# Load order, zero products and first up-projections at the start of a vision tower with experts, and the first expert tile's buffer

## Chip, cores and metric

One core of one Trainium2 chip. The metric is device time in microseconds (us) of one execution; lower is better. fp32 throughout; where a name says "split", an operand is held as two rounded parts (a high and a low one) whose products are summed.

## The reference

```python
x = einsum(patches(input), patch_w) + patch_b        # 64 images, 64 tokens of 192
x = layernorm(x, ln_g, ln_b) + sinusoidal_pe
def ff(y): return gelu(y @ ff1_w + ff1_b) @ ff2_w + ff2_b    # 192 -> 768 -> 192
h = window_attention(ff(x)) + x                      # 12 heads
h = ff(h) + h
h = layernorm(h + grouped_attention(h))              # W_qkv, W_proj, W_gp, alpha
scores = softmax(h @ gate_w.T); top 2 of 16 experts per token
y = sum over chosen experts: (silu(h w1) * (h w3)) w2 * score
z = (silu(h sw1) * (h sw3)) sw2                      # shared expert
out = layernorm(h + y + z)
```

## The kernel before

The 4096 tokens run as 8 tiles (NT) of 512 (TT), each of four blocks of 128 (BPT). Every engine has its own program in `build`, written out by hand; they meet only through semaphores. A `Signal` counts the items of a buffer: `done(t)` is the count at which item t is there, `recycled(t)` the one at which its buffer is free again. PSUM is `PS`, eight banks of 512 columns.

Embedding. SyncE loads the patch weights, tile 0's patches in two halves, the constants, tile 1's patches and then, in a loop, tile t's patches when `em_mm` says that tile t-2's products are done. TensorE runs `embed_mm(t)` (24 products of 192 columns, which the trace shows as 48 passes) and from tile 2 on `embed_tr(t-2)`, eight transposes (16 passes). VectorE's `embed_norm` takes the products out of PSUM and normalises them, GpSimd scales and shifts them (`em_tok`), ScalarE's `embed_xt` copies the transposes into `XT` (`em_xt`). Products of even tiles use banks 0 and 1, of odd tiles 2 and 3; turns of even tiles banks 6 and 7, of odd tiles 4 and 5. ScalarE first issues 18 DMAs for the weights of the next stages (`EARLY`), then the exponential of alpha, on which VectorE's program waits.

Between embedding and feed-forward, TensorE turns the second attention's weights (`pm_turned`), turns tile 6 (`embed_tr(last - 1)`), makes the merged products `wproj2` and `wgp` from ScalarE's copies of the turned weights (`pm_made`, banks 0 and 1), runs `up(0)` and `up(1)`, turns tile 7 and then alternates `up(n + 2)` and `down(n)` over 48 chunks (six per tile). `up` is five passes of 512 columns into bank 6, 7, 4 or 5 (`up_bank`), `down` five more into banks 0 and 1 or 2 and 3. Between them ScalarE takes gelu twice and VectorE the low part (`ff_low`). The high and low parts of the first layer (`ff1_high`, `ff1_low`) and second layer (`w2_high`, `w2_low`) are made on ScalarE and VectorE among the embedding tiles.

Experts. 79 tiles of 128 rows (`ET`). VectorE's step j splits the rows of tile j+1 (`ex_low_rows`), multiplies the hidden of tile j (`ex_hidden`), scales the rows of tile j-1 into one of two buffers `ey` (`ex_rows`, which waits on `e_added`) and splits the weights of tile j+2. GpSimd adds `ey` to the rows in DRAM with an indirect DMA (`ex_add`), after `ex_landed` has seen the add two tiles back land and has raised `e_added`. Ahead of all this GpSimd waits for the last store of the shared expert's rows (`s_acc`), which ScalarE issues.

Of the kernel before, what the change touches and what calls it, by code (L numbers as in the profile page):

```python
# [29 lines left out]
ALU = mybir.AluOpType  # L30
# [142 lines left out]
def build(nc, d, out):  # L173
# [4 lines left out]
    with ExitStack() as ctx:  # L178
# [222 lines left out]
        em_chain = sem("embed_chain")  # L401
# [61 lines left out]
        EARLY = 18  # L463
# [84 lines left out]

        FIRST, SECOND = 0, 1
# [35 lines left out]
        def _(sp):  # L585
# [92 lines left out]
        def _(pe):  # L678
            for s in (em_mm, em_tr, ffs[0]["up"], ffs[0]["down"], ffs[1]["up"], ffs[1]["down"], w_fill, w_s, w_tr, w_pv, w_ot,
                      g_fill, g_a, g_gt, g_grp, g_wt, g_z, g_tr, g_lg, s_tr, s_up, s_dn,  # L680
                      e_tr, e_h1, e_h3, e_ht, e_y):
                s.start(pe)
            pe.wait_ge(patch_w_in, 16)
# [14 lines left out]
            def embed_tr(t, b):  # L698
                pe.wait_ge(em_tok.sem, em_tok.done(t))
                pe.wait_ge(em_xt.sem, em_xt.recycled(t))  # L700
                for j in range(BPT):
                    pe.transpose(PS[:, 6 - 2 * b, P * j:P * j + P], xw[:, b, j, 0:DM], ident)
                    tr = pe.transpose(PS[0:DT, 7 - 2 * b, P * j:P * j + P], xw[:, b, j, DM:D], ident)
# [8 lines left out]

            pe.wait_ge(early_in, 16 * EARLY)
            pe.wait_ge(gp_zero, 3)
            pe.wait_ge(em_raw.sem, em_raw.done(last - 1))
            for s, cols in enumerate((slice(2 * D, 2 * D + DM), slice(2 * D + DM, 3 * D), slice(0, DM),
                                      slice(2 * DM, 2 * DM + DT))):
                n, bank, at = KROWS[s % 2], s // 2, D * (s % 2)
                pe.transpose(PS[0:n, bank, at:at + P], wqkv2[:, 0, cols], ident)
                pe.transpose(PS[0:n, bank, at + P:at + D], wqkv2[0:DT, 1, cols], ident[0:DT, 0:DT])  # L720
            pe.transpose(PS[:, 0, 2 * D:2 * D + P], rows5[:, 3, 0:DM], ident)
            pe.transpose(PS[0:DT, 1, 2 * D:2 * D + P], rows5[:, 3, DM:D], ident).then_inc(pm_turned, 1)
            embed_tr(last - 1, 0)

            pe.wait_ge(pm_copied, 1)
            for part in range(3):
                o = PS[:, part // 2, GROUP_COLS * (part % 2):GROUP_COLS * (part % 2) + GROUP_COLS]
                for k in range(2):
                    n = KROWS[k]
                    left = (turned_b[0:n, k, :] if part == 2 else turned_w[0:n, k, P * part:P * part + P])  # L730
                    pe.matmul(o[:, 0:D], left, wproj2[0:n, k, :], start=k == 0, stop=k == 1)
                for k in range(2):
                    n = KROWS[k]
                    left = (turned_b[0:n, 2 + k, :] if part == 2 else turned_w[0:n, 2 + k, P * part:P * part + P])
                    mm = pe.matmul(o[:, D:GROUP_COLS], left, wgp[0:n, k, :], start=k == 0, stop=k == 1)
            mm.then_inc(pm_made, 1)

# [3 lines left out]
            def ff_parts(s):  # L741
# [26 lines left out]
                return up, down  # L768

# [1668 lines left out]
```

## Time and profile before

| | us |
|---|---|
| median of 3 runs (1278.61 to 1281.49) | 1280.14 |
| the profiled execution | 1281.54 |
| its span | 1279.7 |
| TensorE busy in it | 1192.9 |
| VectorE / ScalarE / GpSimd busy | 752.5 / 606.5 / 551.7 |

Times count from the start of the span. Around the span lie 1.84 us. A row of the timeline gives start, duration, engine, line, operation, result and operands, how many, and in brackets the idle time of the engine ahead of it with what ended it. PE is TensorE, PEld its weight loads, DVE VectorE, ACT ScalarE, POOL GpSimd, SP SyncE; a q behind the name is the engine's queue, where DMAs are issued. The granted clock of TensorE is a share of 2.4 GHz.

### The profile page before, as it was taken

To read this page: it belongs to the slowest core of one execution; us is meant where nothing else is said; L and a number is where in the kernel's file an instruction comes from. 1 tells how busy PE (TensorE), PEld (TensorE's weight loads), DVE (VectorE), ACT (ScalarE), POOL (GpSimd) and SP (SyncE) were. 2 spreads that over 40 slices of the span, in tenths; PEclk is the share of its full clock that TensorE was granted. 3 is DMA by queue.
4 is the path that set the end of the run, shared out by engine and by line. 5 is a ranking of instruction groups with operands and counts; after the bars stand their busy time and mean duration, and the time that the engine had idled before them with its cause. 6 is when DMAs were issued, how large, how long until landed. Compare 5 with 4: busy or idle time off the path is not lost.

```text
span 1279.7 us, 23726 instructions
## 1 busy us (share of the span) xinstructions
PE 1192.9 (93%) x7582; PEld 971.1 (76%) x7582; DVE 752.5 (59%) x1658; ACT 606.5 (47%) x994; POOL 551.7 (43%) x413
## 2 busy tenths in 40 slices
PE   5989999899999999999889999999899999999980
PEld 5987888666666888888778888887677777777760
DVE  2692555666674665767635322233677777777755
ACT  0124555455555555544453222223566666666643
POOL 0443335587883336132034676000466555654530
PEclk9997999999999999999899999999999999999995
DMA  9491000000003000000000645413333333333326
GB/s 296 159 276 55 1 1 1 1 1 2 0 1 92 1 1 1 2 1 1 1 1 13 226 169 157 134 56 151 67 54 52 51 54 51 53 53 51 54 26 200
DMA packets 68787, 82.16 MB, mean 64 GB/s; under 512 B 17088, under 2 KB 62944, under 8 KB 65632
## 3 DMA queue, kind: packets, MB, share of 16 engines
q1 hardware_dynamic: 51600, 63.34, 16.1%
q0 software_dynamic: 14624, 14.36, 7.5%
q10 hardware_dynamic: 2480, 3.30, 1.0%
q8 instruction: 60, 0.98, 0.3%
q14 instruction: 23, 0.19, 0.0%
HBM read 52.46 MB, written 28.51 MB: 63 GB/s over the span
## 4 chain that ended last, share of the span: by engine, by line
PE 60%; DMA 7%; issue 6%; DVE 6%; POOL 2%; ACT 1%; DVEq 0%; POOLq 0%; ACTq 0%
PE PS L1118 10%; PE PS L1209 7%; DMA acc_rows<-mem 6%; PE PS L1129 6%; PE PS L749 4%; PE PS L1193 4%; PE PS L761 3%; PE PS L1183 2%; PE PS L1186 2%; PE PS L1182 2%; PE PS L1202 2%; PE PS L784 2%; PE PS L833 2%; PE PS L764 2%; PE PS L812 2%
## 5 line engine op out<-in xcount | busy, mean ns | idle before, releaser
L2334 POOL DMA_INDIRECT acc_rows<-mem x79 | 186.7, 2363 | 266.3 <-DMA acc_rows<-mem 153.2
L1118 PE MATMUL PS<-rows_split,shared_split 128*128 128x512 f32 x640 | 162.3, 402 | 0.0
L2011 DVE TENSOR_TENSOR ex_weights<-mem,ex_weights 128x1536 fp32r<-128x1536 f32 x79 | 139.0, 1759 | 30.9 <-ACT ex_weights L1479 30.9
L1658 DVE TENSOR_TENSOR ff_inner<-mem,ff_inner 128x512 fp32r<-128x512 f32 x96 | 79.1, 824 | 107.2 <-ACT ff_inner L1305 107.1
L1118 PEld LDWEIGHTS PS<-rows_split,shared_split 128*128 128x128 f32 x640 | 118.4, 188 | 21.6
L749 PE MATMUL PS<-x_split,ff_split 128*128 128x512 f32 x480 | 130.0, 401 | 1.2 <-issue 1.2
L1209 PE MATMUL PS<-mem 128*128 x632 | 123.8, 339 | 0.8 <-ACT mem L1521 0.8
L1479 ACT CAST ex_weights<-mem 128x1536 fp32r x79 | 116.7, 1477 | 14.7 <-issue 4.5
L1209 PEld LDWEIGHTS PS<-mem 128*128 128x128 f32 x632 | 100.5, 189 | 29.3 <-issue 29.3
L1300 ACT ACTIVATE mem<-PS,mem 128x512 f32<-128x512 f32 x96 | 66.2, 690 | 96.7 <-PE PS L749 93.7
L749 PEld LDWEIGHTS PS<-x_split,ff_split 128*128 128x128 f32 x480 | 90.9, 191 | 23.2 <-issue 1.8
L1129 PE MATMUL PS<-mem 128*128 128x192 f32 x512 | 93.3, 327 | 5.1 <-POOL mem L2292 5.1
L1497 ACT ACTIVATE mem<-PS 128x512 f32<-128x512 f32 x64 | 38.3, 599 | 122.2 <-PE PS L1118 122.1
L1129 PEld LDWEIGHTS PS<-mem 128*128 128x128 f32 x512 | 85.6, 189 | 11.0 <-POOL mem L2292 6.6
L1999 DVE TENSOR_TENSOR mem<-mem,PS 128x512 f32<-128x512 f32 x48 | 33.0, 688 | 98.9 <-PE PS L1118 92.5
L2066 DVE TENSOR_TENSOR mem<-mem,PS 128x512 f32<-128x512 f32 x79 | 54.3, 687 | 54.2 <-ACT mem L1526 54.0
L1182 PE MATMUL PS<-ex_weights,ex_x_high 128*128 128x512 f32 x158 | 79.5, 503 | 6.4 <-DVE ex_x_low L2017 4.8
L1526 ACT ACTIVATE mem<-PS 128x512 f32<-128x512 f32 x79 | 47.2, 598 | 77.7 <-PE PS L1193 77.7
L693 PE MATMUL PS<-mem 128*128 128x192 f32 x384 | 69.2, 344 | 13.9 <-DMA mem<-in_patches 8.5
L761 PE MATMUL PS<-ff_inner,ff_split 128*128 128x512 f32 x288 | 82.0, 393 | 0.0
L693 PEld LDWEIGHTS PS<-mem 128*128 128x128 f32 x384 | 67.7, 204 | 14.1 <-issue 14.1
L2307 POOL DMA_INDIRECT sorted_rows<-mem x64 | 61.6, 963 | 23.3 <-issue 18.3
(317 smaller groups left out, 2495.0 us busy)
## 6 DMA issues: line engine op xcount, KB each, us to landing
mem<-in_experts SPq DMA_DIRECT2D x16, 1152.0 KB, 9.4
mem<-in_patches SPq DMA_DIRECT2D x7, 1536.0 KB, 7.5
sorted_rows<-mem SPq DMA_DIRECT2D x1, 7742.0 KB, 32.0
mem<-sorted_rows SPq DMA_DIRECT2D x79, 96.0 KB, 1.9
mem<-acc_rows SPq DMA_DIRECT2D x8, 384.0 KB, 6.5
out_dram<-mem SPq DMA_DIRECT2D x8, 384.0 KB, 2.6
acc_rows<-mem SPq DMA_DIRECT2D x7, 384.0 KB, 3.5
mem<-sorted_rows SPq DMA_DIRECT2D x79, 32.0 KB, 2.3
```

Source lines behind the costliest of these rows:

```text
L693: mm = pe.matmul(PS[:, 2 * b + j // 2, D * (j % 2):D * (j % 2) + D], patches[:, b, k, P * j:P * j + P], wpatch[:, k, :], start=k == 0, sto ...
L749: mm = pe.matmul(PS[:, up_bank(n), :], ff1s[:, w, P * m:P * m + P], s["xs"][:, t % 2, x, :], start=i == 0, stop=i == 4)
L761: pe.matmul(PS[:, 2 * b, :], w2[:, m, part, :], inner[:, half, :], start=m == 0 and i == 0, stop=m == FC - 1 and i == 2)
L1118: mm = pe.matmul(PS[:, 2 + 2 * (m % 2) + g, :], shs[:, w, g, P * m:P * m + P], sx[:, b, x, :], start=i == 0, stop=i == 4)
L1129: mm = pe.matmul(PS[:, 6 + j // 2, D * (j % 2):D * (j % 2) + D], gg[:, m % 2, P * j:P * j + P], shw2[:, m, :], start=m == 0 and j % 2 == 0 ...
L1182: pe.matmul(PS[:, 2 * g + b, :], ex_high[:, b, 0, :], ew[b][:, 0, cols], start=True, stop=False)
L1209: mm = pe.matmul(PS[:, 6 + b, 0:D], egT[:, b, P * q:P * q + P], mem[:, bass.ds(w + 3 * MI + D * q, D)], start=q == 0, stop=q == MI // P - 1)
L1300: act.activation(s["hid"][:, n % 2, :], up, ACT.Gelu_apprx_tanh, bias=bias)
L1479: act.copy(ew[b][:, 0, :], mem[:, bass.ds(w, 3 * MI)]).then_inc(e_w.sem, 1)
L1658: dve.tensor_tensor(inner[:, 1, :], s["hid"][:, n % 2, :], plain(inner[:, 0, :]), ALU.subtract)\
L2011: dve.tensor_tensor(ew[b][:, 1, :], mem[:, bass.ds(w, 3 * MI)], plain(ew[b][:, 0, :]), ALU.subtract)\
L2334: pool.indirect_dma_start(ACC, bass.IndirectOffsetOnAxis(ap=tokidx[:, b:b + 1], axis=0), ey[:, b, :], None, compute_op=ALU.add).then_inc(e ...
```

## The change

- SyncE's loop over patches is written out. The weights that ScalarE's queue loaded are loaded there: behind the patches of tile 2 `ff1_w`, of tile 3 `ff2_w`, of tile 4 `qkv2_w`, `proj2_w`, `gp_w` and `gate_w`, of tile 5 `qkv_w` and `proj_w`. ScalarE's 18 issues go. `ff1_w` counts on `patch_w_in`, the other 15 on `early_in`.
- GpSimd sets 128x512 of `XT` to zero, and TensorE runs four products (WARM) on it into bank 7, ahead of its wait for the patch weights.
- Tile 6 turns in banks 4 and 5 and tile 7 in 2 and 3 (`em_bank`). `up(0)` and `up(1)` stand ahead of the merged products, tile 6's turn behind them, `up(2)`, `down(0)`, `up(3)`, `down(1)` ahead of tile 7's turn. ScalarE keeps the merged products and copies tile 6 behind the gelu of chunk 1, and copies tile 7 behind that of chunk 3.
- ScalarE takes the high parts of `ff2` behind tile 5 rather than tile 2, VectorE the low parts behind tile 7 rather than tile 6.
- GpSimd raises `e_added` twice ahead of its wait for the rows' store, and not behind it.

```diff
@@ names
+        WARM = 4
-        EARLY = 18
+        EARLY = 15
+        def em_bank(t, b):
+            return {last - 1: 4, last: 2}.get(t, 6 - 2 * b)
@@ SyncE
-            with sp.Fori(1, NT // 2) as i:
-                for b in range(2):
-                    sp.wait_ge(em_mm.sem, em_mm.recycled(2 * i + b))
-                    load_patches(2 * i + b, b)
+            def load_rows(dst, src, done, low=0, twice=False):
+                cols = src.shape[-1]
+                sp.dma_start(dst[:, 0, 0:cols], src[0:DM, :]).then_inc(done, 16)
+                sp.dma_start(dst[low:low + DT, 1, 0:cols], src[DM:D, :]).then_inc(done, 16)
+                if twice:
+                    sp.dma_start(dst[DT:P, 1, 0:cols], src[DM:D, :]).then_inc(done, 16)
+
+            for t in range(2, NT):
+                sp.wait_ge(em_mm.sem, em_mm.recycled(t))
+                load_patches(t, t % 2)
+                if t == 2:
+                    load_rows(wff1, d["ff1_w"], patch_w_in, twice=True)
+                if t == 3:
+                    sp.dma_start(wff2, d["ff2_w"]).then_inc(early_in, 16)
+                if t == 4:
+                    load_rows(wqkv2, d["qkv2_w"], early_in, twice=True)
+                    load_rows(wproj2, d["proj2_w"], early_in)
+                    load_rows(wgp, d["gp_w"], early_in)
+                    load_rows(wgate, d["gate_w"], early_in, low=DT)
+                if t == 5:
+                    load_rows(wqkv, d["qkv_w"], early_in, twice=True)
+                    load_rows(wproj, d["proj_w"], early_in)
@@ TensorE
+            pe.wait_ge(warm_set, 1)
+            for n in range(WARM):
+                pe.matmul(PS[:, 7, :], XT[:, 0, 0:P], XT[:, 0, 0:TT], start=True, stop=True)
             pe.wait_ge(patch_w_in, 16)
...
             def embed_tr(t, b):
+                bank = em_bank(t, b)
                 pe.wait_ge(em_tok.sem, em_tok.done(t))
-                pe.wait_ge(em_xt.sem, em_xt.recycled(t))
+                pe.wait_ge(em_xt.sem, em_xt.recycled(t + 1 if t is last - 1 else t))
...
-            embed_tr(last - 1, 0)
+            up, down = ff_parts(ffs[0])
+            pe.wait_ge(em_xt.sem, em_xt.done(last - 2))
+            pe.wait_ge(ff1_low, 1)
+            up(0)
+            up(1)
             pe.wait_ge(pm_copied, 1)
...
             mm.then_inc(pm_made, 1)
+            embed_tr(last - 1, 0)
...
-            up, down = ff_parts(ffs[0])
             pe.wait_ge(em_xt.sem, em_xt.done(last - 1))
-            pe.wait_ge(ff1_low, 1)
-            up(0)
-            up(1)
-            embed_tr(last, 1)
-            pe.wait_ge(em_raw.sem, em_raw.done(last))
-            pe.wait_ge(em_xt.sem, em_xt.done(last))
+            up(2)
             pe.wait_ge(pm_kept, 1)
             pe.wait_ge(w2_high, 2)
             pe.wait_ge(w2_low, 2)
-            for n in range(CHUNKS - 2):
+            down(0)
+            up(3)
+            down(1)
+            pe.wait_ge(em_raw.sem, em_raw.done(last))
+            embed_tr(last, 1)
+            for n in range(2, CHUNKS - 2):
                 up(n + 2)
+                if n == FC:
+                    pe.wait_ge(em_xt.sem, em_xt.done(last))
                 down(n)
@@ ScalarE
-            act.wait_ge(patch_in[0], 16)
-            for dst, name in ((wff1, "ff1_w"), (wff2, "ff2_w"), (wqkv, "qkv_w"), (wproj, "proj_w"),
-                              (wqkv2, "qkv2_w"), (wproj2, "proj2_w"), (wgp, "gp_w"), (wgate, "gate_w")):
...
             for t in range(last - 1):
                 embed_xt(t, t % 2)
                 if t == 2:
+                    act.wait_ge(patch_w_in, 64)
+                    act.copy(ff1s[:, 0:4:2, :], wff1).then_inc(ff1_high, 1)
+                if t == 5:
                     act.wait_ge(early_in, 16 * EARLY)
-                    act.copy(ff1s[:, 0:4:2, :], wff1).then_inc(ff1_high, 1)
                     act.copy(ff2s[0][:, :, 0, :], wff2[:, :, 0:DM]).then_inc(w2_high, 1)
                     act.copy(ff2s[0][:, :, 2, 0:DT], wff2[:, :, DM:D]).then_inc(w2_high, 1)
...
-            embed_xt(last - 1, 0)
...
-                    if s is ffs[0] and n == 0:
+                    if s is ffs[0] and n == 1:
+                        merged_kept()
+                        embed_xt(last - 1, 0)
+                    if s is ffs[0] and n == 3:
                         embed_xt(last, 1)
@@ VectorE
-                if t == 6:
-                    dve.wait_ge(w2_high, 2)
...
+            dve.wait_ge(w2_high, 2)
...
@@ GpSimd
+            pool.memset(XT[:, 0, 0:TT], 0.0).then_inc(warm_set, 1)
             pool.wait_ge(late_in, 64)
...
+            for b in range(2):
+                pool.sem_inc(e_added.sem, 1)
             pool.wait_ge(s_acc, 16 + 16 * NT)
...
-            ex_landed(0, None)
             ex_add(0, 0, None)
-            ex_landed(1, None)
             ex_add(1, 1, 16)
```

## Rows read from the trace of the kernel before

**Rows 1.** The page, busy time of each engine, share of the span, instructions.
```profile
PE 1192.9 (93%) x7582; PEld 971.1 (76%) x7582; DVE 752.5 (59%) x1658; ACT 606.5 (47%) x994; POOL 551.7 (43%) x413
```
**Rows 2.** Waits of TensorE: line, released by whom, us in total, times, longest.
```profile
PE PS L693 <- issue: 5.4, 1, 5.4
...
PE PS L1182 <- DVE ex_x_low L2017: 4.8, 2, 4.6
```
**Rows 3.** Timeline of the front: embedding products, and the first weight DMA of ScalarE.
```profile
8.46 18.60 PE L693 MATMUL PS<-mem 128*128 128x192 f32 x96 [8.46 <-DMA mem<-in_patches]
10.57 0.42 ACTq L1254 DMA_DIRECT2D mem<-in_ff_w  x1
...
32.49 10.73 PE L693 MATMUL PS<-mem 128*128 128x192 f32 x48 [5.43 <-issue]
...
52.61 7.97 PE L693 MATMUL PS<-mem 128*128 128x192 f32 x48
```
**Rows 4.** DMA issues (last: us to landing): patches issued at 6.55, 19.43, 52.06 us.
```profile
mem<-in_patches SPq DMA_DIRECT2D x1, 1536.0 KB, 12.3
...
mem<-in_patches SPq DMA_DIRECT2D x1, 1536.0 KB, 13.0
...
mem<-in_patches SPq DMA_DIRECT2D x1, 1536.0 KB, 6.5
```
**Rows 5.** Windows: length, busy us and passes by engine; granted clock, DMA share, GB/s.
```profile
8.40:12.00 3.60, 3.54 (x11) 3.58 (x12) 0.00 (x0) 0.00 (x0) 0.00 (x0) 1.00 1.11 415
...
27.10:32.50 5.40, 0.01 (x1) 0.04 (x1) 4.95 (x22) 0.00 (x0) 1.81 (x1) 0.87 1.01 326
32.50:36.00 3.50, 3.50 (x11) 3.50 (x12) 3.16 (x14) 0.00 (x0) 1.80 (x1) 0.50 0.82 324
...
87.20:112.00 24.80, 19.56 (x65) 13.55 (x64) 9.88 (x34) 9.55 (x25) 12.53 (x9) 0.66 0.63 181
```
**Rows 6.** Groups by line and form on GpSimd: a fill of 128x512 (mean ns behind busy).
```profile
L2284 POOL MEMSET mem<- 128x512 f32 x2 | 1.1, 526 | 11.0 <-DVE mem L1678 11.0
```
**Rows 7.** Timeline from the second layer's weights to the third up/down pair.
```profile
63.81 0.83 ACT L1275 CAST ff_split<-mem 128x768 fp32r<-128x768 f32 x1
...
64.55 0.51 ACT L1276 CAST ff_split<-mem 128x384 fp32r<-128x384 f32 x1
...
88.45 0.95 DVE L1617 TENSOR_TENSOR ff_split<-mem,ff_split 128x768 fp32r<-128x768 f32 x1
...
93.47 0.48 PE L702 MATMUL PS<-mem 128*128 128x128 f32 x1 [4.04 <-POOL mem L2159]
...
95.23 1.78 PE L731 MATMUL PS<-mem 128*128 128x192 f32 x4
95.48 1.06 ACT L1267 COPY mem<-PS 128x512 f32<-128x512 f32 x2 [4.29 <-PE PS L703]
...
104.39 4.63 PE L749 MATMUL PS<-x_split,ff_split 128*128 128x512 f32 x10
...
116.15 1.33 PE L749 MATMUL PS<-x_split,ff_split 128*128 128x512 f32 x5
```
**Rows 8.** Timeline of the first expert tiles.
```profile
885.15 0.44 ACTq L1543 DMA_DIRECT2D acc_rows<-mem  x1
...
898.65 0.15 DVE L2071 COPY mem<-mem 128x1 f32 x1 [5.87 <-POOLq L2326]
...
900.24 2.36 POOL L2334 DMA_INDIRECT acc_rows<-mem  x1 [103.96 <-DVE mem L2075]
...
901.67 0.77 PE L1182 MATMUL PS<-ex_weights,ex_x_high 128*128 128x512 f32 x1 [4.57 <-DVE ex_x_low L2017]
...
905.32 1.60 POOL L2334 DMA_INDIRECT acc_rows<-mem  x1 [2.71 <-DMA acc_rows<-mem]
...
907.60 0.53 PE L1182 MATMUL PS<-ex_weights,ex_x_high 128*128 128x512 f32 x1
...
912.05 0.53 PE L1182 MATMUL PS<-ex_weights,ex_x_high 128*128 128x512 f32 x1
```

More of the change, by code:

```diff
@@ L400, in build @@
         em_tr, em_xt = signal("embed_transposed", 2), signal("embed_xt", 2, 2)
-        em_chain = sem("embed_chain")
+        em_chain, warm_set = sem("embed_chain"), sem("warm_rows_set")
+        WARM = 4
         ffs = []
@@ L698, in embed_tr @@
             def embed_tr(t, b):
+                bank = em_bank(t, b)
                 pe.wait_ge(em_tok.sem, em_tok.done(t))
-                pe.wait_ge(em_xt.sem, em_xt.recycled(t))
+                pe.wait_ge(em_xt.sem, em_xt.recycled(t + 1 if t is last - 1 else t))
                 for j in range(BPT):
-                    pe.transpose(PS[:, 6 - 2 * b, P * j:P * j + P], xw[:, b, j, 0:DM], ident)
-                    tr = pe.transpose(PS[0:DT, 7 - 2 * b, P * j:P * j + P], xw[:, b, j, DM:D], ident)
+                    pe.transpose(PS[:, bank, P * j:P * j + P], xw[:, b, j, 0:DM], ident)
+                    tr = pe.transpose(PS[0:DT, bank + 1, P * j:P * j + P], xw[:, b, j, DM:D], ident)
                 tr.then_inc(em_tr.sem, 1)
@@ L711, in _ @@
                     embed_tr(t - 2, t % 2)
[L713 to L722, printed above, removed]
-            embed_tr(last - 1, 0)
[L725 to L736, printed above, removed]
             CHUNKS = FC * NT
@@ L768, in ff_parts @@
                 return up, down
+            pe.wait_ge(early_in, 16 * EARLY)
+            pe.wait_ge(gp_zero, 3)
+            pe.wait_ge(em_raw.sem, em_raw.done(last - 1))
+            for s, cols in enumerate((slice(2 * D, 2 * D + DM), slice(2 * D + DM, 3 * D), slice(0, DM),
+                                      slice(2 * DM, 2 * DM + DT))):
+                n, bank, at = KROWS[s % 2], s // 2, D * (s % 2)
+                pe.transpose(PS[0:n, bank, at:at + P], wqkv2[:, 0, cols], ident)
+                pe.transpose(PS[0:n, bank, at + P:at + D], wqkv2[0:DT, 1, cols], ident[0:DT, 0:DT])
+            pe.transpose(PS[:, 0, 2 * D:2 * D + P], rows5[:, 3, 0:DM], ident)
+            pe.transpose(PS[0:DT, 1, 2 * D:2 * D + P], rows5[:, 3, DM:D], ident).then_inc(pm_turned, 1)
+            up, down = ff_parts(ffs[0])
[3 more added lines that the diff above has]
+            up(1)
+            pe.wait_ge(pm_copied, 1)
+            for part in range(3):
+                o = PS[:, part // 2, GROUP_COLS * (part % 2):GROUP_COLS * (part % 2) + GROUP_COLS]
+                for k in range(2):
+                    n = KROWS[k]
+                    left = (turned_b[0:n, k, :] if part == 2 else turned_w[0:n, k, P * part:P * part + P])
+                    pe.matmul(o[:, 0:D], left, wproj2[0:n, k, :], start=k == 0, stop=k == 1)
+                for k in range(2):
+                    n = KROWS[k]
+                    left = (turned_b[0:n, 2 + k, :] if part == 2 else turned_w[0:n, 2 + k, P * part:P * part + P])
+                    mm = pe.matmul(o[:, D:GROUP_COLS], left, wgp[0:n, k, :], start=k == 0, stop=k == 1)
+            mm.then_inc(pm_made, 1)
+            embed_tr(last - 1, 0)
             PARTS = ((0, 0), (0, 1), (1, 0), (2, 2), (3, 2))
@@ L1287, in _, with merged_kept @@
             act.copy(turned_b[0:DT, 1, :], PS[0:DT, 1, 2 * D:2 * D + P]).then_inc(pm_copied, 1)
-            embed_xt(last - 1, 0)
-            act.wait_ge(pm_made, 1)
-            act.copy(merged_raw[:, 0:2, :], PS[:, 0, :].rearrange("p (r n) -> p r n", r=2))
-            act.copy(merged_raw[:, 2, :], PS[:, 1, 0:GROUP_COLS]).then_inc(pm_kept, 1)
+            def merged_kept():
+                act.wait_ge(pm_made, 1)
+                act.copy(merged_raw[:, 0:2, :], PS[:, 0, :].rearrange("p (r n) -> p r n", r=2))
+                act.copy(merged_raw[:, 2, :], PS[:, 1, 0:GROUP_COLS]).then_inc(pm_kept, 1)
             def gelus(s):
@@ L2322, in ex_landed @@
             def ex_landed(b, adds):
-                if adds is not None:
-                    pool.wait_ge(e_acc[b], 16 * adds)
+                pool.wait_ge(e_acc[b], 16 * adds)
                 pool.sem_inc(e_added.sem, 1)
```

27 lines of the change are left out of this document (5 added, 22 removed).

## The prediction, made before the change was run

> **What bounds the kernel now.** I read the page first: TensorE is busy for 93% of the span [rows 1], so the time is its work plus its waits plus what it does at the low clock. Then the waits by engine, longest first, of which two of the longest stand in [rows 2]: one in the embedding, one at the start of the expert stage. Then the timeline around those places and the granted clock by window. Three stretches stand out, and the change touches all three.
>
> First, the front. Two embedding tiles, 96 passes, run from 8.46 us for 18.60; TensorE then waits 5.43 us, and the third tile takes 10.73 where a later one takes 7.97 [rows 3]. The third tile's patches, issued when tile 0's products end, land only 13.0 us after their issue; a load with the queues to itself needs 6.5 [rows 4]. ScalarE's weight DMAs run beside them, from 10.57 on [rows 3]. The clock explains the long third tile: granted 0.87 on average in the wait and 0.50, which is 1.2 GHz, right behind it, with 11 passes in 3.5 us [rows 5]. The first products move as slowly, 11 passes in 3.6 us, although the row says 1.00 there [rows 5]. I take the passes as the witness: the engine starts at the low level, and the rows give a granted clock from before any activity.
>
> Second, the end of the embedding. TensorE waits 4.04 us for the rows of tile 6, whose transposes are next in its program, and goes on at the low clock: from 87.2 to 112 us the mean is 0.66 [rows 5, 7]. The merged products, from 95.23 to 104.39, and the first two up-projections run in it.
>
> Third, the first expert tiles. VectorE waits 5.87 us at the scaling of tile 0's rows until GpSimd, which waits for the store issued at 885.15, frees the buffer; behind that scaling, in VectorE's order, stands the split of tile 3's rows, so TensorE waits 4.57 us and then runs one tile at the low clock [rows 8].
>
> **The change, part by part.**
>
> Weights behind patches. ScalarE's 18 DMAs move into SyncE's order: three behind tile 2's patches, one behind tile 3's, nine behind tile 4's and five behind tile 5's. ScalarE comes to the alpha exponential, on which VectorE's first tile waits, earlier by the length of those issues. The patches of tile 2 then share with nothing: 6.5 us from issue. With tile 0 ending at 8.46 + 7.97 = 16.4, they land at 22.9, before tile 1 ends at 24.4: the 5.43 us go. Tile 1's patches landed 12.3 us after their issue at 6.55, so at 18.85; for the 8.3 us after 10.57 they ran beside ScalarE's loads. With half of that time as their own they would land at 14.7, with none of it saved at 18.85; needed at 16.4. I take 0.2 us of waiting (the range of it is 0 to 2.4). What SyncE pays: nine issues behind tile 4's patches, which must be over before the next patch load, one tile (7.97 plus some 0.9 of transposes) later. At the 415 GB/s that the engines moved in [rows 5], or at half of it, the largest of the four lots, 768 KB, takes 1.9 or 3.8 us behind the patches' 6.5, so it ends 8.4 to 10.3 us after the patch issue; the next patches would start beside its tail at worst and still have about 8.9 us for 6.5. Cost zero, up to 1.5 us for each of two tiles if the slow rate holds. The later copies of the second-layer weights, moved behind tile 5, wait for loads that were asked for two tiles before.
>
> On this the Trainium skill, "DMA: Bandwidth & Descriptors", section "Issuing engines are not separate DMA queues", says that transfers of ScalarE and SyncE run on the same 16 engines and interleave, so the number of issuing engines buys no bandwidth. The 13.0 against 6.5 us agrees with the interleaving; by the rule alone, moving weights to another engine would bring nothing, and the sum would lack the 5.43 us. What I count on is not the queue but the order: the weights are asked for later.
>
> Zero products. GpSimd fills 128x512 (0.53 us by a like memset [rows 6]), then four fp32 products, two passes each, eight passes of 512 columns. The 192-column pass takes about 0.32 us at the low clock (3.5/11) and 0.166 (7.97/48) at the high one, so eight passes are at most 6.8 us and at least 3.5. They start when GpSimd's memset ends, which I put at 1.5 to 2 us, and end between 5 and 8.8: the products that wait for patches at 8.46 are not pushed back by more than 0.3. Gain: 18.60 - 2 x 7.97 = 2.66 us if the first passes then run at the high level. Low end: 0, if zeros do not lift the clock or it falls again in the pause; slightly negative (-0.3). I take 2.66, as activity had lifted the clock both before and after [rows 3, 5], and a pause of up to 3.5 us is shorter than the 4.04 and 5.43 that lost it.
>
> The Trainium skill, "TensorE: Matmul & The Clock Gate", Part 1, says that the throttled state is the default and activity releases it; the granted 1.00 of the first row differs, the passes' pace sides with the page. By that row the zero products would bring nothing, by the page the 2.66.
>
> The third tile, with no wait ahead, saves 10.73 - 7.97 = 2.76. Front: third tile's start 8.46 + 15.94 + 0.2 = 24.6 against 32.49, 7.9; plus 2.76: **10.6 us**. The steps from there to tile 7's products are the same, one after the other on TensorE.
>
> First up-projections among the turns. The weights' turns end at 93.47 - 4.04 = 89.43. At the high clock the work up to the old third up/down pair is: up(0) and up(1), 2.31 (ten passes, half of the 4.63 that they took at the low clock [rows 7]); the merged products 9.16 at the low clock, so 4.6 (both ends: 4.6 and 9.2; I take the half, since the passes before ran at the high level until the pause); two tiles' turns, (95.23 - 93.47)/2 = 0.88 each; up(2), up(3), down(0), down(1), twenty such passes, 4.62. That ends at 102.7. New waits on it: ScalarE now copies the second-layer weights, 0.83 + 0.51 [rows 7], ahead of the turned weights, which TensorE wants after up(1): it hid under the pause before, now 0.7 shows. And up(2) uses the bank in which tile 6's turn lies, so it waits for ScalarE's two copies, 1.06 and the start of them, 1.3. Queued behind ScalarE's wait for the merged products are tile 6's copies and the next gelu, which come after them anyway. VectorE's two subtractions (the first 0.95 [rows 7]) stand behind tile 7's norm instead of ahead of it; tile 7 comes 1.4 earlier, and the first low part is due only at down(0). 102.7 + 2.0 = 104.7 against 116.15: **11.4 us**. With the merged products at the low clock 6.8.
>
> First expert tile. The two increments now stand ahead of GpSimd's wait for the store, so the scaling of tiles 0 and 1 waits for nothing. Saved: 4.57, and the tile at the low clock, (907.60 - 901.67) - (912.05 - 907.60) = 1.48; together 6.05. The wait comes back smaller: the first add cannot start before the store has landed, about 1 us earlier than its 900.24, and lands with the next add's start, 5.08 later, at 904.3; the scaling of tile 2 wants it. Tile 3 now starts at 901.67 - 4.57 = 897.1, so tile 2's scaling, which stands just behind tile 4's start (901.6), waits some 2.6 us, part of which VectorE's slack takes. I give back 1.0 (0 to 2.6): **5.0 us**.
>
> Sum: 10.6 + 11.4 + 5.0 = 27.0. From the profiled execution's 1281.54 that is 1254.5; the runs' median lies 1.4 lower, at 1280.14, which gives 1253.1. Behind each stretch TensorE is the bound and its waits are relative ones, so I let the gain reach the end. I predict **1254**.
>
> **The rivals.** (a) The zero products leave the clock low at 8.46: 2.7 less, 1257. For it: the pause behind them; against it: the 4.04 and 5.43 pauses that it took otherwise. (b) The clock falls in or before the merged products, with their gaps and small passes: 4.6 less and some slow up-projections, 1259 to 1260. (c) The change does not free the experts: the wait moves whole to tile 2's scaling and returns as 3.6 of the 5 us, 1258. For it: the first add still hangs on the store. (d) Weights still in the queue delay patches: 1.5 us for two to four tiles, 1257 to 1260. (e) Slower than before: the adds become the expert stage's pace. They now start in arrears; if every add waited for the one before, at the 5.08 us between the first two instead of the tile's 4.45, TensorE would lose 0.63 per tile. From 43 of the 79 tiles on, 27 us are lost; with all that remain, 76 x 0.63 = 48, so 1302. Against it: after the first two the adds kept up with the tiles.
>
> **How the numbers follow.** Forecast 62% (1250 to 1257), (a) 10%, (b) 10%, (c) 9%, (d) 5%, (e) 2%, 2% for gains that cancel. The low end is the sum with nothing given back and no new waits, 3 to 5 us lower, 1249; the high end takes in (a) to (d) and two of them together, 1261. 0.2% of this kernel is 2.6 us, about what a measurement can tell from no change: faster 0.96, same 0.02, slower 0.02.
>
> **What would show it.** In the changed profile: eight 512-column passes ending shortly before 8.46 and two tiles in 16 us; the third tile's products at about 24.6 with no wait, 7.97 long; the merged products in about 4.6 us with the granted clock at 1.00, with waits of about 0.7 and 1.3 beside them; in the experts VectorE's wait at tile 2 in place of tile 0, and no TensorE wait above 1.5. Wrong would be: patches that land later than 8.9 us after their issue from tile 3 on, a granted clock of 0.50 between the zero products and the third tile or in the merged products, or adds further behind their tiles with each tile.

## The result, and the profile after

| | before | after |
|---|---|---|
| median, us | 1280.60 (1278.61 to 1281.49, 4 runs) | 1261.53 (1260.54 to 1263.21, 4 runs) |
| profiled execution, us | 1281.54 | 1260.54 |
| its span, us | 1279.7 | 1258.8 |

The ratio is 0.9847, 95% interval 0.983 to 0.9864: faster, by 19.1 us or 1.5%. In a second comparison on another chip (experiment 9, below) it is 0.9875 (0.9855 to 0.9894). The forecast was 1254 us with a range of 1249 to 1261: the sign is right, the time is 7.5 us longer than forecast, and the median lies half a microsecond outside the range.

TensorE still bounds the kernel. The page's busy line, as [rows 1] before:

```profile
PE 1187.1 (94%) x7590; PEld 963.8 (77%) x7590; DVE 753.6 (60%) x1658; ACT 606.3 (48%) x994; POOL 554.9 (44%) x414
```

Waits of TensorE after (line, released by whom, us in total, times, longest), against [rows 2]. The 5.4 and the 4.0 us are gone, the expert wait fell from 4.6 to 1.0, and two new ones stand in the list: 5.0 ahead of the zero products (L706) and 1.1 ahead of the third up-projection (L748).

```profile
PE PS L706 <- issue: 5.0, 1, 5.0
...
PE PS L1213 <- DVE ex_x_low L2034: 1.2, 2, 1.0
PE PS L748 <- ACT mem L1278: 1.1, 1, 1.1
```

**Front.** The timeline of TensorE, and GpSimd's fill, against [rows 3]:

```profile
1.35 0.52 POOL L2155 MEMSET mem<- 128x512 f32 x1 [0.84 <-POOLq L2448]
...
5.00 5.95 PE L706 MATMUL PS<-mem 128*128 128x512 f32 x8 [5.00 <-issue]
...
10.79 16.41 PE L717 MATMUL PS<-mem 128*128 128x192 f32 x100
```

The zeros are there at 1.87, but the products on them start at 5.00. The embedding products, which began at 8.46 before, follow them at 10.79. It was not the patches that they waited for: the first half, issued at 1.39, landed 6.9 us later, at 8.3.

```profile
mem<-in_patches SPq DMA_DIRECT2D x1, 768.0 KB, 6.9
```

After that the products run as forecast: 100 passes in 16.41 us, no wait ahead of the third tile. The first turn, which follows the third tile's products, starts at 34.19; it started at 43.06 before: **8.87 us gained, 10.6 forecast**.

**Middle.** The timeline from the first up-projections on, against [rows 7], and the windows of one microsecond over it (length, busy time and passes by engine, granted clock, DMA share, GB/s):

```profile
83.09 1.11 PE L791 MATMUL PS<-mem 128*128 128x192 f32 x4 [0.20 <-ACT mem L1300]
84.13 0.80 PE L795 MATMUL PS<-mem 128*128 128x64 f32 x4
84.86 1.11 PE L791 MATMUL PS<-mem 128*128 128x192 f32 x4
...
86.62 1.11 PE L791 MATMUL PS<-mem 128*128 128x192 f32 x4
87.67 1.01 PE L795 MATMUL PS<-mem 128*128 128x64 f32 x4
88.61 0.47 PE L727 MATMUL PS<-mem 128*128 128x128 f32 x1
...
91.72 2.50 PE L748 MATMUL PS<-x_split,ff_split 128*128 128x512 f32 x5 [1.15 <-ACT mem L1278]
...
98.71 1.40 PE L748 MATMUL PS<-x_split,ff_split 128*128 128x512 f32 x5
```

```profile
87.00:88.00 1.00, 1.00 (x6) 0.59 (x4) 1.00 (x2) 0.00 (x0) 0.92 (x1) 1.00 1.09 314
88.00:89.00 1.00, 1.00 (x5) 0.82 (x5) 1.00 (x3) 0.29 (x1) 1.00 (x1) 0.55 1.09 313
...
94.00:95.00 1.00, 1.00 (x4) 0.78 (x3) 0.00 (x0) 0.74 (x2) 0.92 (x2) 0.53 0.00 0
95.00:96.00 1.00, 1.00 (x6) 0.81 (x5) 0.44 (x1) 0.53 (x1) 1.00 (x2) 1.00 0.00 0
```

Before, the clock was lost in the pause ahead of 93.47 [rows 5, 7]. Now it is lost at 88, without a pause: between 83.09 and the fall TensorE's record has no idle stretch at all. But its passes are sparse there: four of 192 columns take 1.04 us (83.09 to 84.13), 0.26 each, where a pass of as many columns takes 0.166 in the embedding (7.97 us for 48 [rows 3]). Tile 6's turn, the third up-projection and most of the first down-projection run at 0.50. The fifth up-projection, with the same work behind it in both kernels, starts at 98.71 against 116.15 [rows 7]. That is 17.44 earlier, 8.87 of it from the front: **8.57 us gained, 11.4 forecast**.

**Experts.** VectorE's wait, GpSimd's adds and TensorE's wait, against [rows 8]:

```profile
882.99 2.69 POOL L2353 DMA_INDIRECT acc_rows<-mem  x1 [102.71 <-DMA acc_rows<-mem]
888.40 1.60 POOL L2353 DMA_INDIRECT acc_rows<-mem  x1 [2.72 <-DMA acc_rows<-mem]
```

```profile
888.35 0.15 DVE L2088 COPY mem<-mem 128x1 f32 x1 [2.46 <-POOLq L2345]
```

```profile
891.36 0.47 PE L1213 MATMUL PS<-ex_weights,ex_x_high 128*128 128x512 f32 x1 [0.97 <-DVE ex_x_low L2034]
```

The scaling of tile 0 no longer waits; that of tile 2 waits 2.46 for the first add, and a TensorE wait of 0.97 is left. From the first expert product to tile 5's, 27.61 us before (884.44 to 912.05) are 23.04 now (868.32 to 891.36): **4.57 us gained, 5.0 forecast**.

Those three make 22.0 us, and the span fell by 20.9. In between, 1.3 us go the other way, near 605 us, in a stretch that the change does not touch (experiments 8 and 12).

### The profile page after: what moved, and what is told of

Read it like the earlier page. It is cut to its first block, busy times and chain, and to the rows that moved or that the text cites. A ratio compares the mean times of both kernels' runs of the same rounds, so it can differ in the third digit from the quotient of the medians.

```text
span 1258.8 us, 23717 instructions
## 1 busy us (share of the span) xinstructions
PE 1187.1 (94%) x7590; PEld 963.8 (77%) x7590; DVE 753.6 (60%) x1658; ACT 606.3 (48%) x994; POOL 554.9 (44%) x414
## 4 chain that ended last, share of the span: by engine, by line
PE 60%; DMA 7%; issue 7%; DVE 6%; POOL 2%; ACT 1%; DVEq 0%; POOLq 0%; ACTq 0%; SPq 0%
PE PS L1149 11%; PE PS L1240 7%; DMA acc_rows<-mem 7%; PE PS L1160 6%; PE PS L748 4%; PE PS L1224 4%; PE PS L760 3%; PE PS L1214 2%; PE PS L1217 2%; PE PS L1213 2%; PE PS L1233 2%; PE PS L814 2%; PE PS L863 2%; PE PS L763 2%; PE PS L842 2%
## 5 line engine op out<-in xcount | busy, mean ns | idle before, releaser
L748 PE MATMUL PS<-x_split,ff_split 128*128 128x512 f32 x480 | 129.1, 399 | 1.1 <-ACT mem L1278 1.1
L1240 PEld LDWEIGHTS PS<-mem 128*128 128x128 f32 x632 | 100.5, 189 | 29.4 <-issue 29.4
L748 PEld LDWEIGHTS PS<-x_split,ff_split 128*128 128x128 f32 x480 | 90.2, 189 | 23.5 <-ACT mem L1278 1.6
L1160 PE MATMUL PS<-mem 128*128 128x192 f32 x512 | 93.3, 327 | 5.1 <-POOL mem L2310 5.1
L1160 PEld LDWEIGHTS PS<-mem 128*128 128x128 f32 x512 | 85.6, 189 | 11.0 <-POOL mem L2310 6.6
L1319 ACT ACTIVATE ff_inner<-PS,mem 128x512 fp32r<-128x512 f32 x96 | 65.3, 680 | 0.0
L760 PEld LDWEIGHTS PS<-ff_inner,ff_split 128*128 128x128 f32 x288 | 54.4, 189 | 12.6 <-DVE ff_inner L1675 0.2
```

The source lines that it names most:

```text
L748: mm = pe.matmul(PS[:, up_bank(n), :], ff1s[:, w, P * m:P * m + P], s["xs"][:, t % 2, x, :], start=i == 0, stop=i == 4)
L760: pe.matmul(PS[:, 2 * b, :], w2[:, m, part, :], inner[:, half, :], start=m == 0 and i == 0, stop=m == FC - 1 and i == 2)
L1160: mm = pe.matmul(PS[:, 6 + j // 2, D * (j % 2):D * (j % 2) + D], gg[:, m % 2, P * j:P * j + P], shw2[:, m, :], start=m == 0 and j % 2 == 0 ...
L1240: mm = pe.matmul(PS[:, 6 + b, 0:D], egT[:, b, P * q:P * q + P], mem[:, bass.ds(w + 3 * MI + D * q, D)], start=q == 0, stop=q == MI // P - 1)
L1319: act.activation(s["ring"][n % 3][:, 0, :], up, ACT.Gelu_apprx_tanh, bias=bias)\
```

## The experiments

The first four ran on one chip (before there 1284.49 us), the next four on a second (1282.56), the last four on a third (1281.65); all with five rounds, ratios against the kernel before on the same chip. The changed kernel stood beside the last four alone (experiment 9), so the medians of 1 to 8 are not compared with its median directly.

| | median, us | ratio, 95% |
|---|---|---|
| 1 no zero products | 1263.31 | 0.9839 (0.9815 to 0.9862) |
| 2 zero products first | 1261.35 | 0.9825 (0.9805 to 0.9846) |
| 3 store's wait back | 1265.86 | 0.9856 (0.9833 to 0.9878) |
| 4 denser merged products | 1259.69 | 0.9821 (0.9800 to 0.9842) |
| 5 old order of the middle | 1266.42 | 0.9872 (0.9854 to 0.9891) |
| 6 tile 6's turn early | 1257.27 | 0.9805 (0.9787 to 0.9822) |
| 7 (2), (4) and (6) | 1258.39 | 0.9811 (0.9794 to 0.9828) |
| 8 (7) and one pause filled | 1256.43 | 0.9799 (0.9782 to 0.9816) |
| 9 the changed kernel again | 1264.27 | 0.9875 (0.9855 to 0.9894) |
| 10 (6) again | 1256.71 | 0.9805 (0.9791 to 0.9819) |
| 11 (2) and (6) | 1257.11 | 0.9816 (0.9802 to 0.9830) |
| 12 (11) and two pauses filled | 1255.07 | 0.9789 (0.9775 to 0.9802) |

The intervals of 1 to 4 overlap one another, so for these the verdict is read from their traces: distances between two fixed points of the program, each in one execution.

**1. No zero products.**

```diff
-        WARM = 4
+        WARM = 0
```

> The changed kernel without the four zero products. Theory (the zero products start at 5.0 us and push the first embedding products from 8.46 to 10.79, so they cost what their clock gains): the first products start at 8.4 to 8.5 us and run at the low clock until about 14, the third tile's products end about 35, within 1 us of the changed kernel's 34.2; time 1261 to 1263. Rival (the zero products bring the 2.7 us of the prediction): the third tile ends 2.5 us later, 36.7, time 1264.

TensorE's timeline, and two windows of the first tile:

```profile
9.36 17.70 PE L717 MATMUL PS<-mem 128*128 128x192 f32 x96 [9.36 <-DMA mem<-in_patches]
27.48 8.04 PE L717 MATMUL PS<-mem 128*128 128x192 f32 x48 [0.42 <-issue]
```

```profile
9.40:12.00 2.60, 2.60 (x8) 2.60 (x9) 0.00 (x0) 0.00 (x0) 0.00 (x0) 1.00 1.06 391
...
14.00:18.00 4.00, 4.00 (x27) 4.00 (x26) 1.07 (x7) 0.17 (x1) 1.05 (x4) 1.00 0.41 175
```

Without zeros the first tile runs at 8 passes in 2.6 us and later at 27 in 4.0, so the slow start is real; the granted clock of these rows, 1.00 throughout, does not show it, the passes do. The Trainium skill, "TensorE: Matmul & The Clock Gate", Part 1, has the throttled state as the default that activity releases, and the passes agree.

Two tiles take 17.70 here and 18.60 in [rows 3], because the slow stretch was shorter in this execution. Windows of half a microsecond, first of the kernel before, then of this one: the pace has risen from 3 passes to 5 by 14.5 us before, by 13.5 here.

```profile
13.50:14.00 0.50, 0.50 (x3) 0.50 (x2) 0.00 (x0) 0.00 (x0) 0.36 (x2) 1.00 1.04 442
14.50:15.00 0.50, 0.50 (x5) 0.50 (x4) 0.00 (x0) 0.00 (x0) 0.12 (x1) 1.00 0.86 362
```

```profile
12.50:13.00 0.50, 0.50 (x3) 0.50 (x2) 0.00 (x0) 0.00 (x0) 0.00 (x0) 1.00 1.00 407
13.50:14.00 0.50, 0.50 (x5) 0.50 (x4) 0.00 (x0) 0.04 (x1) 0.01 (x1) 1.00 1.03 442
```

The third tile's products end at 35.35 against 34.19 with zeros: the zero products are worth **1.2 us** by this pair of traces, not 2.66. How exact that is stays open: the first patches landed at 9.1 here and at 8.3 in the changed kernel, and in the six other traces with the zeros as they stand (3, 4, 5, 6, 9, 10) this end lies from 33.6 to 34.8. The rest of the front's gain, 43.06 to 35.35 or 7.7 us, comes without zeros; no run puts only the old order of the loads back.

**2. Zero products ahead of TensorE's opening increments.** Every engine first raises the semaphores of its free buffers; TensorE has 27 such increments ahead of the wait for the zeros.

```diff
+            pe.wait_ge(warm_set, 1)
+            for n in range(WARM):
+                pe.matmul(PS[:, 7, :], XT[:, 0, 0:P], XT[:, 0, 0:TT], start=True, stop=True)
...
                 s.start(pe)
-            pe.wait_ge(warm_set, 1)
-            for n in range(WARM):
-                pe.matmul(PS[:, 7, :], XT[:, 0, 0:P], XT[:, 0, 0:TT], start=True, stop=True)
```

> The changed kernel with the zero products ahead of TensorE's 27 opening increments. Theory (the 27 increments, at some 0.1 us or more each, hold TensorE until 5.0): the zero products start at about 1.9 us, right behind the fill, end by 8.5, the first embedding products start at 8.4 to 8.6 and run at the high clock; the third tile ends about 32.2, 2 us ahead of the changed kernel; time 1259.5. Rival (TensorE's program is not there before 5 us, whatever its first instruction): the products start at 5.0 as before and nothing moves.

```profile
1.94 6.63 PE L702 MATMUL PS<-mem 128*128 128x512 f32 x8 [1.94 <-POOL mem L2155]
...
10.37 23.97 PE L717 MATMUL PS<-mem 128*128 128x192 f32 x144 [1.80 <-issue]
```

The products now start at 1.94, when the zeros are there, so it was the increments that held TensorE until 5.00. But the patches landed only at 10.3 in this execution, and the third tile ended at 34.2, as in the changed kernel. Its median tells nothing apart.

**3. The store's wait back ahead of the increments.**

```diff
-            for b in range(2):
-                pool.sem_inc(e_added.sem, 1)
             pool.wait_ge(s_acc, 16 + 16 * NT)
...
+            pool.sem_inc(e_added.sem, 1)
             ex_add(0, 0, None)
+            pool.sem_inc(e_added.sem, 1)
             ex_add(1, 1, 16)
```

> The changed kernel with the two increments of the expert rows' buffers back behind the wait for the store. Theory: the wait of 4.6 us before tile 3 and the tile at the low clock come back, the wait of 1.0 at tile 5 goes: 4.6 us more, 1266. Rival (the wait only moved, and the adds behind the store pace the tiles): under 1.5 us more.

```profile
887.83 0.58 PE L1213 MATMUL PS<-ex_weights,ex_x_high 128*128 128x512 f32 x1 [4.18 <-DVE ex_x_low L2034]
```

The wait is back, 4.18 us. From the first to the last product of that line it is 353.0 us, as before (353.4), against 348.8 in the changed kernel: this part of the change is worth **4.2 to 4.6 us**, and it stays to the end.

**4. Denser merged products.** Three products of 512 columns, whose sums are thrown away, behind the first and the second third.

```diff
+                for extra in range(3 if part < 2 else 0):
+                    pe.matmul(PS[:, 5, :], ff1s[:, 0, 0:P], ffs[0]["xs"][:, 0, 0, :], start=True, stop=True)
```

> The changed kernel with three more 512-column products (results unused) behind the first and behind the second third of the merged products. Theory (the clock fell at 88 us because the merged products, with their short passes and gaps, left TensorE too little to do, with no pause over 0.2 us): it stays at 1.00 through the turn of tile 6 and the third up-projection; six passes cost 1.4, the low clock's 2.9 us go, so 1.5 less, 1260. Rival (the fall has another cause, such as the 0.2 and 1.15 us waits): the granted clock still falls to 0.50 near 89 to 90 us and the time is 1.4 us more, 1263.

The same windows as above:

```profile
87.00:88.00 1.00, 1.00 (x5) 0.71 (x5) 1.00 (x3) 0.00 (x0) 1.00 (x1) 1.00 1.09 313
88.00:89.00 1.00, 1.00 (x6) 0.64 (x5) 1.00 (x2) 0.00 (x0) 1.00 (x1) 1.00 1.09 312
89.00:90.00 1.00, 1.00 (x9) 0.93 (x9) 0.06 (x1) 0.57 (x2) 1.00 (x1) 1.00 1.09 314
...
91.00:92.00 1.00, 0.44 (x2) 0.39 (x3) 0.00 (x0) 0.51 (x2) 1.00 (x1) 1.00 0.87 244
```

More work on TensorE, and less time: the clock holds, also through the wait of 1.15 us that is still there. From the start of the merged products to the fifth up-projection it is 97.08 - 82.63 = 14.45 us, against 98.71 - 83.09 = 15.62, though the six extra passes take 1.5 (from one third to the next it is 1.77 and 1.76 without them, 2.56 and 2.47 with them). So the low clock cost **2.7 us** in the changed kernel's trace. It varies: the 15.62 come again in experiments 3 and 9 (to 0.01), but in 1 and 2 the distance is 17.1, and the fall cost some 4.1.

**5. The old order of the middle**, with the rest of the change. Banks, ScalarE's copies and the first up and down products go back with it.

```diff
-            up(0)
-            up(1)
+            embed_tr(last - 1, 0)
...
-            embed_tr(last - 1, 0)
...
+            up(0)
+            up(1)
+            embed_tr(last, 1)
```

> The changed kernel with the old order of the middle alone: turn of tile 6 ahead of the merged products, first two up-projections behind them, tile 7's turn ahead of the third, ScalarE's copies as before. Theory (the new order was worth 8.6 us, as the two profiles' distances between the third embedding tile and the fifth up-projection say): about 1270 us (1268.5 to 1271.5), ratio 0.990 to 0.992, a wait of about 4 us for tile 6's rows, and the merged products at the low granted clock for 9 us. Rival (the earlier weights and copies already bring most of what the order was credited with): under 1266, with a wait under 2 us at tile 6's turn.

```profile
83.73 0.48 PE L727 MATMUL PS<-mem 128*128 128x128 f32 x1 [2.92 <-POOL mem L2167]
...
94.66 4.49 PE L748 MATMUL PS<-x_split,ff_split 128*128 128x512 f32 x10
...
105.90 1.33 PE L748 MATMUL PS<-x_split,ff_split 128*128 128x512 f32 x5
```

Neither number held: 1266.42, between the two. The wait for tile 6's rows is 2.92 us, not 4.04; the fifth up-projection starts at 105.90, and with the front's 0.3 taken off that is 6.9 later than in the changed kernel. So of the 8.57 about 6.9 belong to the new order, and 1.7 came to the old order too, 1.1 of them as the shorter wait. That is one pair of traces, and 1.7 of the 6.9 are lost again near 605 us, where the stretch of experiments 8 and 12 takes 127.5 us in this trace and 129.2 in the changed kernel's. The medians, 1266.42 against 1261.53 and 1264.27 of the changed kernel on other chips, stand 4.9 and 2.2 apart, and the intervals of the ratios overlap. What made tile 6's rows earlier (VectorE's subtractions, now behind the loop, stood ahead of them) was not tried alone.

**6 and 10. Tile 6's turn ahead of the last third of the merged products**, and its copies on ScalarE ahead of those of the merged products.

```diff
             for part in range(3):
+                if part == 2:
+                    embed_tr(last - 1, 0)
...
-                    if s is ffs[0] and n == 1:
-                        merged_kept()
-                        embed_xt(last - 1, 0)
+                    if s is ffs[0] and n == 0:
+                        embed_xt(last - 1, 0)
+                    if s is ffs[0] and n == 1:
+                        merged_kept()
```

> Tile 6's turn moved ahead of the last third of the merged products, and ScalarE's two copies of it ahead of those of the merged products. Theory: the 1.15 us wait ahead of the third up-projection goes, but the clock still falls near the end of the merged products, since their passes are as they were; about 1260.4 us (1259.5 to 1261.5), some 6 to 8 us at 0.50 behind. Rival (the 1.15 us wait is only covered by another, as for the copies of the merged products ahead of the first down-projection): 1261.5 and a new wait of 1 us there.

> Tile 6's turn ahead of the last third of the merged products once more. Theory (the early copies take the wait away, and with the wait the low stretch): 3 to 4.5 us less than the changed kernel beside it, about 1257 us, granted clock 1.00 from 82 to 98 us. Rival (the high clock of its first profile was luck, and only the 1.15 us wait is gained): 1.0 to 1.5 us less than the changed kernel, with a fall before 91 us.

The third up-projection in experiment 6, and windows of 10:

```profile
88.70 1.43 PE L748 MATMUL PS<-x_split,ff_split 128*128 128x512 f32 x5
```

```profile
87.00:88.00 1.00, 1.00 (x7) 0.55 (x5) 1.00 (x3) 0.79 (x2) 1.00 (x1) 1.00 1.09 313
88.00:89.00 1.00, 1.00 (x6) 0.84 (x6) 0.39 (x1) 1.00 (x3) 1.00 (x1) 1.00 1.09 312
```

No wait and no fall in either trace: more than I expected of experiment 6, where only the 1.15 us were to go. The fifth up-projection starts at 94.59 in it, 4.1 ahead of the changed kernel, 0.5 of that from the front. Experiment 10 stood on one chip with 9: 1256.71 against 1264.27, the intervals of the ratios apart. The turn's passes of 128 columns start 0.11 us apart at the high clock (86.27 and 86.38 in 6), as dense for their columns as the embedding's; that this is what holds the clock is likely, but no run separates it from the changed order.

**9. The changed kernel again**, beside 10 to 12.

> The changed kernel as it is, beside the three that follow. Theory: 1259.5 to 1262 us; the granted clock falls to 0.50 in the last third of the merged products or right behind them, with no pause before it, as in the four profiles of that order so far. Rival (the fall there is an accident of single executions): no fall between 82 and 91 us.

```profile
88.00:89.00 1.00, 1.00 (x5) 0.81 (x5) 1.00 (x3) 0.27 (x1) 1.00 (x1) 0.55 1.09 313
```

The fall is there again, as in all five traces with this order of the merged products (after, 1, 2, 3 and 9), at points from 86.4 to 89.3 us. The median is 2.3 above the upper end of my expectation; two of its four runs, 1265.42 and 1268.0, have no trace, and what slowed them stays open.

**7. Three repairs together** (2, 4 and 6).

> Three repairs together: zero products ahead of TensorE's opening increments, tile 6's turn ahead of the last third of the merged products, three extra 512-column products behind each of the first two thirds (their sums are thrown away). Theory: the terms add, 2.3 at the front where the first patches land by 8.6 us, 1.2 and 1.8 in the middle: 1256.2 us (1255 to 1258.5), granted clock 1.00 from 82 to 97 us, no wait at the third up-projection. Rival (first patches land as late as in the zero-first run, 10.3 us, more often than not): front gain 0.4, 1258 to 1259.

**11. Two of them** (2 and 6).

> The early turn and the zero products ahead of TensorE's opening increments, no extra products. Theory (the extra products cost six passes, 1.4 us, and were not needed once the turn is early): first embedding products at the landing of the patches, 8.4 to 9.2 us, instead of 10.0 to 10.8; 0.8 to 1.6 us less than the early turn alone, about 1256 us. Rival (patches land later than 10 us as often as not, as in the zero-first run): no less than the early turn alone.

```profile
1.93 5.79 PE L702 MATMUL PS<-mem 128*128 128x512 f32 x8 [1.93 <-POOL mem L2157]
9.20 8.04 PE L717 MATMUL PS<-mem 128*128 128x192 f32 x48 [1.47 <-issue]
17.41 8.07 PE L717 MATMUL PS<-mem 128*128 128x192 f32 x48 [0.17 <-DMA mem<-in_patches]
25.72 8.04 PE L717 MATMUL PS<-mem 128*128 128x192 f32 x48 [0.24 <-issue]
```

The terms do not add. The trace of 11 starts the embedding products at 9.20, that of 10 at 10.23, but both end the third tile at 33.6: starting earlier, 11 waits for the patches of tiles 1 and 2. Those of tile 2, issued at 17.27, land only 8.4 us later, at 25.6. Against 10 on the same chip it gains nothing (1257.11 and 1256.71). In 7 the clock held at 1.00 from 82 to 98 us, and the six extra passes cost what they take: 88.70 for the third up-projection became 89.89.

**8 and 12. Pauses filled.** Near 605 us, in the last tile's grouping, TensorE waits 3.82 us for ScalarE and a little later 1.6 for VectorE. Fourteen products of 512 columns go into the first pause (8), in 12 seven more into the second; their sums are thrown away.

```diff
                 grp_turn_probs(t)
+                for extra in range(14 if t == last else 0):
+                    pe.matmul(PS[:, 5, :], wqk[:, 0, 0:P], x_group[t % 3][:, 0, :], start=True, stop=True)
...
+                for extra in range(7 if t == last else 0):
+                    pe.matmul(PS[:, 5, :], wqk[:, 0, 0:P], x_group[t % 3][:, 0, :], start=True, stop=True)
                 grp_turn_weights(t)
```

> As the three repairs together, and fourteen 512-column products into a free bank in the pause of 3.8 us near 604 us (the last tile's grouping; their sums are thrown away). Theory (that pause costs the clock, whose return took 6.0 us in the kernel before and 8.7 in the changed one): the granted clock stays at 1.00 there, the distance from the last up-projection to the first shared-expert product falls from 128.5 to about 125, so 3 to 4 us less than the three repairs: 1252.5 us (1251.5 to 1255). Rival (that stretch is paced by ScalarE and VectorE, not by TensorE's clock): under 1 us less, with longer waits of TensorE in it.

> As before it, with fourteen 512-column products in the pause of 3.8 us near 604 us and seven in the pause of 1.7 us behind it (their sums are thrown away). Theory (with one pause filled the clock fell in the second one): the granted clock stays at 1.00 from 598 to 616 us, the distance from the last up-projection to the first shared-expert product is 125 to 126 us instead of 128, 2 to 3 us less than without the fill, about 1254 us. Rival (ScalarE and VectorE pace that stretch): under 1 us less.

Windows of two microseconds: the changed kernel, then 8, then 12.

```profile
606.00:608.00 2.00, 0.00 (x0) 0.00 (x0) 1.66 (x11) 1.95 (x5) 0.00 (x0) 0.73 0.00 0
...
614.00:616.00 2.00, 2.00 (x10) 2.00 (x9) 0.00 (x0) 1.00 (x2) 0.00 (x0) 0.50 0.00 0
616.00:618.00 2.00, 2.00 (x14) 2.00 (x12) 0.00 (x0) 0.00 (x0) 0.00 (x0) 0.71 0.00 0
```

```profile
606.00:608.00 2.00, 0.44 (x2) 0.44 (x3) 1.87 (x5) 0.92 (x3) 0.00 (x0) 0.78 0.00 0
608.00:610.00 2.00, 2.00 (x12) 2.00 (x11) 0.91 (x2) 0.59 (x1) 0.00 (x0) 0.50 0.00 0
```

```profile
608.00:610.00 2.00, 1.67 (x21) 1.43 (x22) 1.86 (x6) 2.00 (x5) 0.00 (x0) 1.00 0.00 0
610.00:612.00 2.00, 2.00 (x16) 1.64 (x14) 1.91 (x4) 0.63 (x2) 0.00 (x0) 1.00 0.00 0
```

With one pause filled the clock fell in the next; with both it held. From the last up-projection to the first shared-expert product the traces have 129.2 us in the changed kernel, 128.0 in 7, 127.9 in 11, 127.1 in 8 and 125.9 in 12: **2.0 us for both pauses**, and the same in the medians (1257.11 to 1255.07). Without fills it lies from 127.5 to 129.2 in the other traces. For 8 I had forecast 125 and 3 to 4 us less, and its rival under 1 us: the trace, 0.9 less than 7, sides with the rival, the medians, 2.0 less with overlapping intervals, lie between them. Here lies the 1.3 us that the changed kernel lost against the one before, whose stretch takes 128.0: behind the same 3.82 us pause the low clock lasted some 9 us in its trace and some 6 in that of before.

The trace of 12 holds a warning, too. Windows of half a microsecond over the merged products:

```profile
85.50:86.00 0.50, 0.50 (x4) 0.40 (x4) 0.50 (x3) 0.00 (x0) 0.00 (x0) 0.60 1.09 314
86.00:86.50 0.50, 0.50 (x3) 0.38 (x4) 0.50 (x3) 0.00 (x0) 0.01 (x1) 0.50 1.09 314
```

The clock fell ahead of the early turn, and this profiled execution is the slowest of the five of 12 (1258.82; the others 1253.62 to 1255.26). The early turn held the clock in three traces of four (6, 10, 11), the extra products in three of three (4, 7, 8). Whether both together are better than the turn alone can't be told from these runs.

Experiment 12 has the lowest median of the study, 0.9789 of the time before; its interval overlaps those of 6, 7, 8 and 10.

## Why the prediction missed

The profiled execution after is 6.0 us above the sum made for it (1260.54 against 1254.5). The rest of the 7.5 is that its median lies 1.0 above its trace, while I had rounded mine down by 0.5. By part, the front brought 1.7 less than its term, the middle 2.8 and the experts 0.4; 1.3 went near 605 us, and 0.2 came back behind the last product. The steps that failed are the start of the zero products and the clock in the merged products.

- **Zero products: failed.** "They start when GpSimd's memset ends, which I put at 1.5 to 2 us … not pushed back by more than 0.3." The memset did end at 1.87. I had looked at the engine that makes the zeros and not at what stands ahead of the wait in TensorE's own program: 27 increments, to 5.00 us. They pushed the first products back by 2.3 us, to 10.79, though the patches were there at 8.3. The clock part of the reasoning held (the first embedding passes run at the high pace), but the term was 1.2 us (experiment 1), not 2.66. Rival (a), zeros that leave the clock low, fell. Moving the products to the front of the program did not bring the rest, since then the patches of tiles 1 and 2 come last (11). My 8.46 for the first products was taken from one trace; the first landing lies from 7.9 (6) to 10.3 (2) over the traces.
- **Weights behind patches: right in kind, too short for tile 2.** No wait ahead of the third tile in the changed kernel, and rival (d), delayed patches, fell: from tile 3 on they landed 6.2 to 7.7 us after their issue. But "6.5 us from issue" did not hold for tile 2: 7.0 in the changed kernel, at 25.8, and with the zero products first (2, 7, 8, 11, 12) they landed at 25.3 to 25.9, though issued at 17.1 to 18.4. So the 24.6 for the third tile was out of reach there even without the delay of the zero products; what these patches share with is not shown. The Trainium skill, "DMA: Bandwidth & Descriptors", section "Issuing engines are not separate DMA queues", says that DMAs of all issuing engines interleave on the same 16 engines. That agrees with the 13.0 us of before beside ScalarE's loads and the 7.0 now, but no run here changes the queue without the order.
- **Merged products: failed.** "I take the half, since the passes before ran at the high level until the pause." Two steps are wrong in it. At the high level a third takes 1.77 us (83.09 to 84.86), so all three 5.3, not 4.6: these passes did not halve, and why they stand so far apart was not tried. And the pause was not needed for a fall. This was rival (b), to which I gave one chance in ten; the fall stands in all five traces of this order, and it cost 2.7 us in the changed kernel (4). The Trainium skill, "TensorE: Matmul & The Clock Gate", section "A second HAM failure mode: psum-queue depth-cycling", tells of a kernel whose clock swings because TensorE idles for short moments between groups of matmuls. This record has no such moments (busy 1.00 from 87 us on to the fall), only passes set wide apart. I had read only waits as a danger to the clock.
- **New waits in the middle: right in kind, too large in size.** 0.2 for 0.7 and 1.15 for 1.3.
- **The order as a whole** got more credit than it is due: 1.7 of the 8.57 us come with the old order as well (5).
- **First expert tile: right.** 4.57 for 5.0. The wait came back at tile 2's scaling (2.46 for 2.6), and 0.97 of it reached TensorE where I gave back 1.0. Rival (c) would have left a wait of 3.6, rival (e) a stage that grows longer with each tile; the stage is 4.6 shorter to its end (348.8 for 353.4).
- **"Behind each stretch TensorE is the bound … so I let the gain reach the end": nearly right.** 1.3 of 22.0 were lost behind a pause that the change left alone, in a low stretch whose length differs between executions; 2.0 can be had there (12).

## What to carry to other kernels

Read a pause in which TensorE loses its clock and a stretch of small passes as the same danger: look at the granted clock in both, and put dense work into them, useful if there is some. Here six passes of 512 columns held the clock in three traces of three, and eight transposes that were due anyway in three of four. Before counting on an early instruction, count what stands ahead of it in its own engine's program, semaphore increments included. And price a stage at the other clock level from a row at that level, not by halving.

## What was not expected of the hardware

- The clock fell from 1.00 to 0.50 while TensorE had no pause in the record, in merged products of 192 and 64 columns, whose passes stood wider apart than the embedding's, at points from 85.6 to 89.3 us.
- Such falls also come elsewhere, in single executions. In experiment 2, with waits of at most 0.6 us around, a window of the attention stage, whose neighbour ahead is granted 1.00, reads as below. Experiment 3 had one near 235 us, among waits of 1.6 and 0.9. From the fifth up-projection to the last it is 396.2 us in 2 and 395.3 in 3, against 391.7 to 392.0 in all other traces, and both executions were the slowest of their kernel's. A shorter fall between 207 and 233 us stands in the traces of before and of 1, 7, 10, 11 and 12, and does not lengthen that distance: not every fall costs time.

```profile
365.00:375.00 10.00, 9.12 (x64) 6.18 (x65) 5.12 (x9) 4.61 (x11) 7.93 (x9) 0.56 0.01 2
```

- Behind the same pause of 3.82 us the low stretch lasted from some 6 to some 9 us.
- TensorE's 27 opening increments took until 5.00 us; with the products ahead of them (11) the first embedding products still started within 0.1 us of the landing of their patches (9.20 and 9.1).
